# A mixture-of-experts block after attention: the gate's weight fold moved into the attention's last head, and the first row fetches moved into the gate's block

### What does this kernel compute?

```python
x = x + attention(layernorm(x))            # x: (4, 32, 32, 192), 12 heads of 16, n = 1024 keys a head, projected by proj_w, proj_b
t = x.reshape(4, 1024, 192)                # 4096 tokens
n = layernorm(t)
gate = n @ Wg.T + bg                       # 8 experts
vals, idx = top_k(gate, 1)                 # one expert for each token, its weight softmax(vals) is 1
h = silu(n @ W1[e].T) * (n @ W2[e].T)      # 469 wide
t = t + h @ W3[e].T                        # for the token's own expert e only
```

### What was edited?

The six pairs of the fold's matmuls go into the attention block, in the last head, ahead of its second group of scores; VectorE's copies and the chain that prepares the raw gate columns go there too, ahead of the last head's normalization. TensorE gets 3 filler matmuls of 512 columns ahead of the last turn of the attention's output, 8 behind it, and 3 in the gate's block where the fold was. In the routing the matmuls that find the tokens wait for two tiles at a time and not for eight. VectorE computes `slot_token` ahead of `tile_expert`, and GpSimd issues the first five fetches at the end of the gate's block. The 17 filler matmuls at the start of `experts` stay.

```diff
@@ attention, TensorE
+            def fold_gate():
+                pe.wait_ge(tile_max, KT * BH)
+                pe.wait_ge(ones_set, 1)
+                pe.wait_ge(g.gate_loaded, GATE_CONSTS)
+                for at_col, lhs, rows in ((0, g.proj_out[:, :, 0:C], C), (EXPERTS, g.proj_out[:, :, C:], C + 1), (2 * EXPERTS, None, P)):
+                    for c in range(2):
+                        of = ones_c[:] if lhs is None else lhs[:, c, :]
+                        last = nc.tensor.matmul(max_ps[0][0:rows, at_col:at_col + EXPERTS], of, g.gate_w[:, c, :],
+                                                start=(c == 0), stop=(c == 1), skip_group_check=True)
+                last.then_inc(folded, 1)
             def step(s):
                 for u in range(PAIR_TILES):
+                    if u == 1 and not s.after(1):
+                        fold_gate()
...
             pe.wait_ge(exp_done, 2 * KT * BH)
+            keep_busy(3)
             turn_out(BH - 1)
+            keep_busy(8)
@@ attention, VectorE
             steps(dve, BH, SLOTS, step)
+            dve.wait_ge(folded, 1)
+            nc.vector.tensor_copy(g.proj_w[0][:, D:XW], max_ps[0][0:C, 0:EXPERTS]).then_inc(fold_copied, 1)
...
+            nc.vector.tensor_tensor(raw, from_x[:], by_tile(x_std[:]), ALU.mult).then_inc(base_chain, 1)
             normalize(BH - 1, HEADS - 1, B - 1, True)
@@ gate_and_route
-    LT = 8
+    LT = 2
@@ gate_and_route, GpSimd
             for s in range(STEPS):
                 split_low(s)
+            pool.wait_ge(x1_stored, 16 * STEPS)
+            for j in range(SLOTS):
+                pool.wait_ge(tn_stored[j], 16 * len(range(j, STEPS, SLOTS)))
+            pool.wait_ge(slots_ready, 1)
+            fetch = fetcher(pool, g, pool.to_reg(T - 1))
+            for n in range(R - 1):
+                fetch(n)
@@ gate_and_route, TensorE
+            def keep_busy(times):
+                for _ in range(times):
+                    nc.tensor.matmul(fill_ps[:], g.ident16[:], group_no[:].rearrange("p s t -> p (s t)")[:, 0:HALF], start=True, stop=True)
...
             turn_attention(0)
-            pe.wait_ge(ones_set, 3)
-            fold_gate()
+            keep_busy(3)
             turn_attention(1)
-            pe.wait_ge(fold_copied, 2)
+            pe.wait_ge(ones_set, 1)
@@ gate_and_route, VectorE, end of the routing
+            dve.wait_ge(found_ready, 1)
+            then(... vacant, vacant, found ...)
+            nc.vector.tensor_copy(g.slot_token[:], found[:]).then_inc(slots_ready, 1)
             then(nc.vector.tensor_tensor(passed[:], ...))
             ...
             then(nc.vector.tensor_copy(g.tile_expert[:], experts_f[:]))
-            dve.wait_ge(found_ready, 1)
-            then(... vacant, vacant, found, slot_token ...)
@@ experts, GpSimd
-            for n in range(R - 1):
-                fetch(n)
```

More of the change, by code:

```diff
@@ L582, in attention @@
         recip = sb("recip", [P, KT])
+        ones_c, x_std, from_x = sb("ones_c", [C, P]), sb("x_std", [P, TT]), sb("from_x", [P, TT, EXPERTS])
         max_ps = [ctx.enter_context(nc.psum_tensor(f"max_ps{i}", [P, N], F32)) for i in range(2)]
@@ L602, in attention @@
         split = sem("weights_split")
+        ones_set, folded, fold_copied, base_chain = sem("fold_ones"), sem("folded"), sem("fold_copied"), sem("base_chain")
         w3_whole, w3_parts = sb("w3_whole", [P, W3]), sb("w3_parts", [P, 2, W3], F16)
@@ L947, in normalize @@
                 nc.vector.tensor_tensor(dst, by_tile[:, :, :, 0:HD], by, ALU.mult).then_inc(att_done, 1)
+            nc.vector.memset(ones_c[:], 1.0).then_inc(ones_set, 1)
             for n, tiles in ((0, KT), (1, 6)):
@@ L963, in _ @@
             steps(dve, BH, SLOTS, step)
+            dve.wait_ge(folded, 1)
+            nc.vector.tensor_copy(g.proj_w[0][:, D:XW], max_ps[0][0:C, 0:EXPERTS]).then_inc(fold_copied, 1)
+            nc.vector.tensor_copy(g.proj_w[1][:, D:XW], max_ps[0][0:C + 1, EXPERTS:2 * EXPERTS]).then_inc(fold_copied, 1)
+            nc.vector.tensor_copy(g.gate_sum[:], max_ps[0][:, 2 * EXPERTS:3 * EXPERTS]).then_inc(fold_copied, 1)
+            nc.vector.reciprocal(x_std[:], g.x_rstd[:]).then_inc(base_chain, 1)
+            dve.wait_ge(fold_copied, 3)
+            by_tile = lambda ap: ap.rearrange("p (t o) -> p t o", o=1).broadcast_to([P, TT, EXPERTS])
+            by_expert = g.gate_sum[:].rearrange("p (o e) -> p o e", o=1).broadcast_to([P, TT, EXPERTS])
+            raw = g.x_sb[:, :, D:XW]
+            nc.vector.tensor_tensor(from_x[:], by_tile(g.x_shift[:]), by_expert, ALU.mult).then_inc(base_chain, 1)
+            dve.wait_ge(base_chain, 2)
+            dve.wait_ge(g.gate_loaded, GATE_CONSTS)
+            nc.vector.tensor_tensor(from_x[:], raw, from_x[:], ALU.subtract).then_inc(base_chain, 1)
+            dve.wait_ge(base_chain, 3)
+            nc.vector.tensor_tensor(raw, from_x[:], by_tile(x_std[:]), ALU.mult).then_inc(base_chain, 1)
             normalize(BH - 1, HEADS - 1, B - 1, True)
@@ L986 @@
                 "tile_no": [P, FFN_TILES, EXPERTS], "group_no": [P, SG, TT], "lane_no": [P, P], "tile": [P, TT], "lane_of": [P, 1]}
+GATE_CONSTS = 16 * (6 + 8 + len(ROUTE_TABLES))
 HALF_TABLES = ("tri", "ones", "group_no", "lane_no")
@@ L996, in gate_and_route @@
     BANKS, SLOTS, LATE = 3, 3, 5
-    CONSTS = 16 * (6 + 8 + len(ROUTE_TABLES))
     FULL = T // FT
-    LT = 8
+    LT = 2
     ended = {last - 1: r for r, (_, last) in enumerate(ROOTS)}
@@ L1012, in gate_and_route @@
         warm = sb("warm2", [P, 1])
-        ones_c, x_std = sb("ones_c", [C, P]), sb("x_std", [P, TT])
-        gate_sum, from_x, from_shift = sb("gate_sum", [P, E]), sb("from_x", [P, TT, E]), sb("from_shift", [P, TT, E])
+        gate_sum, from_shift = g.gate_sum, sb("from_shift", [P, TT, E])
         psum = lambda name, shape: ctx.enter_context(nc.psum_tensor(name, shape, F32))
@@ L1017, in gate_and_route @@
         p_ps = [psum(f"proj_ps{i}", [P, HALF]) for i in range(BANKS)]
-        fold_ps = psum("fold_ps", [P, HALF])
+        fill_ps = psum("fill_ps", [P, HALF])
         experts_loaded, ones_set, rows_zeroed, warmed = sem("experts_loaded"), sem("gate_ones"), sem("rows_zeroed"), sem("warmed")
@@ L1025, in gate_and_route @@
         x1_stored, tn_stored = sem("x1_stored"), [sem(f"tn_stored{j}") for j in range(SLOTS)]
-        folded, fold_copied, base_chain, logits_done = sem("folded"), sem("fold_copied"), sem("base_chain"), sem("logits_done")
+        logits_done, slots_ready = sem("logits_done"), sem("slots_ready")
         tri, ones, expert, run, fills, tile_no, group_no, lane_no, tile, lane_of = (g.route_tables[name] for name in ROUTE_TABLES)
@@ L1084, in _ @@
                 split_low(s)
+            pool.wait_ge(x1_stored, 16 * STEPS)
[5 more added lines that the diff above has]
+                fetch(n)
         @block.tensor
         def _(pe):
-            pe.wait_ge(g.gate_loaded, CONSTS)
+            pe.wait_ge(g.gate_loaded, GATE_CONSTS)
             def turn_attention(s):
@@ L1200, in _ @@
         def _(dve):
-            nc.vector.memset(ones_c[:], 1.0).then_inc(ones_set, 1)
+            nc.vector.memset(at[1][C:C + 1, :, :], 1.0).then_inc(ones_set, 1)
             nc.vector.memset(warm[:], 1.0).then_inc(ones_set, 1)
-            nc.vector.memset(at[1][C:C + 1, :, :], 1.0).then_inc(ones_set, 1)
             wide = lambda ap, n: ap.rearrange("p (t o) -> p t o", o=1).broadcast_to([P, ap.shape[1], n])
             per_tile = lambda ap, n: ap.rearrange("p (o e) -> p o e", o=1).broadcast_to([P, n, ap.shape[1]])
[L1206 to L1218, removed]
             def residual(s):
@@ L1314, in _ @@
                 nc.vector.tensor_scalar(in_lane[:, t, :], lane_no[:], lane[:, t:t + 1], None, ALU.is_equal).then_inc(placed, 1)
+            dve.wait_ge(found_ready, 1)
+            then(nc.vector.tensor_scalar(vacant[:], found_ps[:, 0:SG], 0.0, float(T + P), ALU.is_equal, ALU.mult))
+            then(nc.vector.scalar_tensor_tensor(vacant[:], found_ps[:, 0:SG], float(P), vacant[:], ALU.mult, ALU.add))
+            then(nc.vector.scalar_tensor_tensor(found[:], found_ps[:, SG:2 * SG], -float(P), vacant[:], ALU.add, ALU.add))
+            nc.vector.tensor_copy(g.slot_token[:], found[:]).then_inc(slots_ready, 1)
             then(nc.vector.tensor_tensor(passed[:], ends[:].rearrange("p (o e) -> p o e", o=1).broadcast_to([P, FFN_TILES, E]), tile_no[:], ALU.is_le))
@@ L1319, in _ @@
             then(nc.vector.tensor_copy(g.tile_expert[:], experts_f[:]))
-            dve.wait_ge(found_ready, 1)
-            then(nc.vector.tensor_scalar(vacant[:], found_ps[:, 0:SG], 0.0, float(T + P), ALU.is_equal, ALU.mult))
-            then(nc.vector.scalar_tensor_tensor(vacant[:], found_ps[:, 0:SG], float(P), vacant[:], ALU.mult, ALU.add))
-            then(nc.vector.scalar_tensor_tensor(found[:], found_ps[:, SG:2 * SG], -float(P), vacant[:], ALU.add, ALU.add))
-            then(nc.vector.tensor_copy(g.slot_token[:], found[:]))
 def load_experts(sp, g, loaded):
```

(13 more changed lines are left out.)

### What did one profiled run look like?

How to read it: one execution, slowest core, us unless ns; L and a number is a source line. 1 busy time by engine, 2 the same in 40 slices (tenths; PEclk the granted TensorE clock), 3 DMA queues, 4 the chain that set the end, 5 groups by cost and what they waited for, 6 DMA issues and landing times. The chain is left out here.

```text
span 851.1 us, 31578 instructions
## 1 busy us (share of the span) xinstructions
PE 783.4 (92%) x11612; PEld 469.9 (55%) x11612; DVE 710.3 (83%) x995; ACT 627.9 (74%) x1173; POOL 292.3 (34%) x437
## 2 busy tenths in 40 slices
PE   4999889999999999999999999999989618999994
PEld 1677832444444444444444444444439616999994
DVE  5876777999999999999999999999915795888883
ACT  3676624888888888888888888888883745766662
POOL 5541200013342343311324235341101513677762
PEclk9999975999999999999999999999998858999997
DMA  6245973344544545434444446543205524555450
GB/s 183 75 128 128 390 293 96 101 128 140 140 133 126 140 140 144 130 100 130 141 141 141 135 127 183 151 136 99 54 2 205 192 99 92 121 130 133 129 116 10
DMA packets 89816, 114.46 MB, mean 134 GB/s; under 512 B 40347, under 2 KB 57017, under 8 KB 88226
## 3 DMA queue, kind: packets, MB, share of 16 engines
q1 hardware_dynamic: 78496, 79.33, 33.2%
q0 software_dynamic: 9952, 27.45, 11.9%
q10 hardware_dynamic: 1314, 6.96, 2.1%
HBM read 77.38 MB, written 33.19 MB: 130 GB/s over the span
## 5 line engine op out<-in xcount | busy, mean ns | idle before, releaser
L932 DVE TENSOR_REDUCE neg_max<-max_ps 128x1 f16<-128x1024 f32 x384 | 453.0, 1221 | 30.9 <-PE max_ps L773 23.2
L915 ACT ACTIVATE probs<-ring_ps 128x512 f32<-128x512 f32 x768 | 413.2, 596 | 61.8 <-PE ring_ps L807 51.5
L807 PE MATMUL ring_ps<-q_side,k_side 113*32 113x512 f16 x3072 | 240.8, 386 | 5.1 <-ACT probs L915 1.4
L819 PE MATMUL out_ps<-probs,values 128*32 128x256 f32 x3072 | 200.3, 380 | 0.2 <-ACT probs L915 0.2
L773 PE MATMUL max_ps<-k_side,q_side 48*128 48x256 f16 x1536 | 136.8, 279 | 4.5 <-ACT ident L890 2.2
L819 PEld LDWEIGHTS out_ps<-probs,values 128*32 128x32 f32 x3072 | 92.6, 110 | 70.7 <-issue 1.0
L664 POOL COPY max_copies<-neg_max 128x32 f16<-128x32 f16 x48 | 10.1, 210 | 337.8 <-DVE neg_max L932 337.8
L807 PEld LDWEIGHTS ring_ps<-q_side,k_side 113*32 113x32 f16 x3072 | 73.7, 95 | 88.3 <-ACT probs L915 34.2
L773 PEld LDWEIGHTS max_ps<-k_side,q_side 48*128 48x128 f16 x1536 | 48.3, 95 | 114.0 <-issue 75.2
L1456 PE MATMUL hid_ps<-slot_t,w_top 128*118 128x128 f16 x312 | 68.5, 220 | 1.0 <-DMA slot_t<-slot_rows 0.8
L1460 PE MATMUL hid_ps<-slot_t,w_tail 128*118 128x128 f16 x312 | 68.4, 219 | 0.0
(11 more groups left out here) (244 smaller groups left out, 1301.0 us busy)
## 6 DMA issues: line engine op xcount, KB each, us to landing
q_side<-rel_split SPq DMA_DIRECT2D x376, 64.0 KB, 2.5
q_side<-qk_split SPq DMA_DIRECT2D x188, 64.0 KB, 2.5
rel_split<-expert_weights ACTq DMA_DIRECT2D x6, 1024.0 KB, 5.5
rel_split<-expert_weights SPq DMA_DIRECT2D x6, 1024.0 KB, 6.3
q_side<-qk_split SPq DMA_DIRECT2D x47, 128.0 KB, 2.8
k_side<-qk_split SPq DMA_DIRECT2D x141, 32.0 KB, 1.7
token_rows<-tn_parts SPq DMA_DIRECT2D x8, 512.0 KB, 3.2
expert_weights<-in_w_t POOLq DMA_DIRECT2D x32, 117.2 KB, 3.3
```

The lines of the kernel that those rows point to most:

```text
L807: last = nc.tensor.matmul(ring_ps[turn_of(k) % BANKS][at:at + COLS, :], k_side[slot(s)][:, tile * P + at:tile * P + at + COLS], queries, s ...
L819: last = nc.tensor.matmul(out_ps[quarter * 2 * HD:(quarter + 1) * 2 * HD, :], values[j][:, tile, :], probs[:, u % 2 * GROUP + 2 * i + quar ...
L915: nc.scalar.activation(probs[:, u % 2 * GROUP + i, :], ring_ps[turn_of(k) % BANKS][:], ACT.Exp).then_inc(exp_done, 1)
L932: nc.vector.tensor_reduce(neg_max[:, j % 2, t:t + 1], max_ps[t % 2][:], AX, ALU.max, negate=True).then_inc(tile_max, 1)
```

### How long did it take before?

| what | value |
|---|---|
| time, median of 3 | 848.62 us |
| the profiled execution's own time | 853.03 us |
| its span in the trace | 851.1 us |
| PE busy | 783.4 us (92%) |
| DVE busy | 710.3 us (83%) |
| ACT busy | 627.9 us (74%) |
| POOL busy | 292.3 us (34%) |
| attention's last DVE instruction ends | 638.72 us |
| first instructions of the gate's block | 639.00 us |
| first instruction of the experts' block | 705.57 us |

### What happened to the run time?

The edit cost 0.99% of the run time.

The changed kernel takes 856.26 us (median of 4 runs, 856.0 to 858.78) against 848.41 us before (median of 4, 847.0 to 850.33). The ratio is 1.0099, with a 95% interval of 1.0073 to 1.0126: slower by about 8 us. The profiled execution of the kernel after took 858.78 us by itself, with a span of 856.8 us.

A forecast was written before the change was run, and what follows sets the result against it. Two block changes bound the kernel: half-clock TensorE at the gate's block start, and the routing's end, where the next block waits for all engines. 848.6 - 2.0 (front) + 4.9 (back) = 851.5 us, range 845.5 to 855.5.

The forecast's parts named there:

- a block's end waits for GpSimd: End of the routing: five fetches, 6.4 us, now inside the gate's block; fillers and weight copies come after, about 5.7 us lost.
- way to the other side: Gate's block end doesn't wait for GpSimd's issued fetches; `experts` starts only 0.5 us later, front's gain stays: about 847 us.
- the size of that wait: Gate's block end: GpSimd ends near 710.7 us, TensorE's 17 fillers start near 711.2 in place of 705.6.
- the front: Attention's end and start of the gate's block: worth about 3.8 us, less fillers and last-head fold, gains about 2.0 us.
- The clock's part: Start of the gate's block: granted clock 1.00 throughout, transposes about 1.0 us in place of 1.92, first projection step half as long.
- The price: Attention's end: 8 fillers hold the block's end back some 1.3 us; the last head's fold loses perhaps 0.5 us.
- The earlier slot numbers: End of the routing: `slot_token` comes about 0.8 us earlier, near 704.2 us.
- a little is given back: Experts' block: rows there early give back the wait of about 0.8 us for the third tile's transposed rows.

### Why was the prediction wrong?

**The cause of the measured outcome.** The kernel became 7.9 us slower because the first five indirect fetches of token rows were issued inside the gate's block, and a block ends for all engines only when the transfers that GpSimd issued in it have landed. With the five fetches alone put into the gate's block of the kernel before, and the slot numbers computed first, it took 856.8 us against 848.2; with all of the change but the fetches it took 848.3. In the traces the time from the finished slot numbers to TensorE's first instruction of the experts' block went from 0.55 to 10.15 us.

**Right: a block's end waits for GpSimd.** The prediction said that TensorE's fillers, ScalarE's and VectorE's weight copies would come behind the fetches and no longer beside them. They did. Its way to the other side, that the block would end without waiting for the issued fetches and the time would be 847 us, is excluded: the experts' block started 10.15 us behind the slot numbers and not about 2.

**Wrong step: the size of that wait.** The prediction put the end of the wait at GpSimd's last record plus 0.5 us: the fillers' start at 711.2 against 705.6 (5.6 us, for which its text says 5.7), with slot numbers 0.8 us earlier, so about 6.5 us lost from the slot numbers to the fillers. Measured were 9.6 us. Two parts of it were mis-sized:
- The wait ends not with GpSimd's record of the last fetch but with the landing of its data, so that the next block starts 2.8 us behind the record and not 0.5: 2.3 us more. Four other kernels show the mechanism. With one fetch in the gate's block the next block starts 2.9 us behind its record. A memset of 2.04 us on GpSimd behind the last fetch leaves the gap at 2.9 us. With a plain load of 1.57 MB in place of the fetches, for which no instruction waits, the gap is 7.8 us, and the next block starts 0.8 us behind the last packets and 0.4 us behind the landing. And with the fetches alone, the last one lands 3.2 us behind the start of its record, at 708.6, and the next block starts at 709.13, 0.5 us behind the landing.
- The first fetch starts 0.99 us behind the end of the write it waits for. The prediction's own times (slot numbers at 704.2, 6.4 us of fetches, GpSimd's end at 710.7) leave 0.1 us for that: 0.9 us more.

The Trainium skill, "DMA: Bandwidth & Descriptors", section "Anatomy of one DMA — SWDGE (gpsimd) path", says that a transfer's semaphore can't be raised before its last byte is confirmed in the target, and that this receipt is most of a fixed cost of about 2 us. The traces agree that the landing comes behind the last packets, but with a smaller size, about 0.4 us: for the last fetch of the kernel with the fetches alone (packets until about 708.2, landing at 708.6) and for the load of 1.57 MB (until about 708.5, landing at 709.0). Here the measurement decides. In the kernel after, the gap of 2.8 us is 1.9 us of packets behind GpSimd's last record and 0.9 us from the last packets to the next block's start.

**Missed: the fillers took longer.** The prediction kept the 17 fillers of the experts' block, which bridge TensorE's wait for its first rows, at 5.0 us; in the profiled execution after they took 6.50 us, with a granted clock of 0.50 from 711 to 717 us, where before it was 0.50 until 708 and 1.00 from 709. That is 1.5 us of the profiled difference, but the runs don't establish it as an effect of the change: with the fetches alone in the kernel before, behind the same 11 us of idle TensorE, the fillers took 5.10 us, and with one fetch, behind 6 us of idle time, 6.22 us. Taking the 17 fillers out left the time at 855.8 us, since the hidden matmuls then ran at half clock. The Trainium skill, "TensorE: Matmul & The Clock Gate", section "Part 1: The HAM clock gate (the "warmup" mystery)", says that how many matmuls run at the low clock varies from run to run of the same kernel. The traces here are one for each kernel, so they don't show that by themselves; the spread of 5.0 to 6.5 us for the same 17 matmuls, in no order of the idle time ahead of them, would fit it.

**Right in its sum, with steps that offset each other: the front.** The front was to win 2.0 us at the start of the gate's block, by the fold taken out of it and TensorE at full clock. From ScalarE's copy of the last head but one to the point where VectorE starts to place the tokens, the trace after is 2.3 us shorter than before. The clock's part came true: the granted clock stays at 1.00 where it was 0.50, and TensorE starts its third group of transposes 4.0 us sooner behind the block's start (5.5 us behind it in place of 9.5; predicted 3.8 for the whole). Up to 0.6 us of this may be a difference between executions: with the fetches alone, where the front is that of before, it was 8.9 us. The price was mis-sized: the fold cost 1.3 us in the last head and not 0.5, the 8 fillers 1.2 us at the block's end and not 1.3, 2.6 us in all with a small rest, against 1.8. A further 0.9 us won later in the block, which the prediction had not named, made up for it. The earlier slot numbers, predicted at 0.8 us, gave 0.9, though not by VectorE's order alone: in the kernel with the fetches alone, where the matmuls that find the tokens still wait for eight tiles, that order gave 0.1. But no gain in the time is shown. With the fetches back in the experts' block the kernel took 848.3 us against 848.2 (ratio 1.0003, 0.9986 to 1.0021). There the block starts 1.3 us later behind the slot numbers than before, since VectorE writes the tiles' experts behind them in this order, and the rest, 1.4 us in one pair of traces, isn't resolved.

**Right: a little is given back.** The rows that are there early were to return the wait of 0.8 us for the third tile's transposed rows. That wait, 0.79 us in the trace before, is gone in the trace after. The stretch from the first hidden matmul to the end was 1.3 us shorter in the trace after, and 0.7 us with the fetches alone.

**The sum.** With the two mis-sized parts of the wait in place the prediction's own sum, 851.5 us, becomes 851.5 + 2.3 + 0.9 = 854.7 us, against 856.26 measured. Another 1.5 us for slower fillers would give 856.2, but that agreement is in part luck: the fillers' time differs from trace to trace, and the same pair of traces has the whole kernel 6.6 us longer from the common point, where the medians differ by 7.9. The other 1.3 us are not in this pair of traces, and their cause stays open.

### What carries over to other kernels?

Issue early only what the end of a block needn't wait for: a transfer from GpSimd's queue in a block's last microseconds is waited for by every engine, from issue to landing (3.2 us for the last fetch here, plus 1.3 us for each one ahead of it), though no instruction asks for it. When a transfer is moved across such a boundary, price the boundary by the time of its landing and by all the work on other engines that ran beside it and now runs behind it. To see it in a trace, look for the stretch in which no engine has a record, and compare its end with the last packets. Ask also which engine issues the transfer: stores of 1024 KB issued by SP and ScalarE went across a block's end in this kernel without holding it.

### What did the runs show of the hardware?

- A block of the program ends for all engines 0.8 to 1.0 us behind the last packets of indirect fetches issued by GpSimd, and 0.8 us behind those of a load of 1.57 MB. Where the landing is on record, the next block starts 0.4 to 0.5 us behind it.
- Transfers issued by SP and ScalarE are not waited for in this way: the block behind `project` started at 116.46 us, while a store of 1024 KB from ScalarE landed at 118.2 and one from SP at 121.3.
- GpSimd can work while its fetches are under way: a memset of 2.04 us behind the last fetch left the block's start 2.9 us behind that fetch's record, against 2.8 without it.
- GpSimd's fetch of 128 rows by index has a record of 1.0 us and follows the one before it at 1.3 us; behind a wait for VectorE's write the first came 0.99 us after that write's end.
- TensorE's 17 fillers of 472 columns took 5.0 to 6.5 us at the start of the same block, with no order by the idle time ahead of them: 5.10 us behind 11.0 us of idle TensorE, 6.22 behind 5.9.
